# Latent attention: weight folds inside the query steps instead of in front of them

### Which function is being tuned?

```python
q_hk  = (hidden_q @ Wq.T).reshape(Bv, Sv, H, K)            # H = 16 heads, K = 128
q_big = jnp.einsum('bshk,hkq->bshq', q_hk, w_kc_q)         # 192 wide
q_big = _apply_rope(q_big, sin_q[None, :, None, :], cos_q[None, :, None, :])
kv_r  = _apply_rope(kv_c, sin_k[None], cos_k[None])        # 64 wide
q_r = jnp.einsum('bshq,hqr->bhsr', q_big, W_qr)
k_r = jnp.einsum('bld,hdr->bhlr', kv_r, W_kr)
scores = jnp.einsum('bhsr,bhlr->bhsl', q_r, k_r)
attn = jax.nn.softmax(scores, axis=-1)
ctx_c = jnp.einsum('bhsl,bld->bhsd', attn, kv_r)
ctx_lat = jnp.einsum('bhsd,hkd->bhsk', ctx_c, w_kc_kv)
out = ctx_lat.transpose(0, 2, 1, 3).reshape(Bv, Sv, H * K) @ Wo.T
```

### Which lines change?

Fold 0 stands before the steps; fold h+1 is computed at the end of step 2h, behind the three products of that step. All folds use bank 1, one region for each of their results. The query product has bank 0 alone, so the product of step s waits for ScalarE's copy of step s-1 (before: of step s-2). ScalarE now makes both copies of a fold, ahead of its query copy in each odd step, and VectorE none. The wait of the first 192-wide product for all folds is gone; the product with a fold waits for that fold. On the DMA queue, the loads of the folds of heads 8 to 15 come behind the loads of the tables, keys and values, each ahead of the query weights of the same heads.

```diff
@@ SyncE
-            for t in range(2, NA):
-                sp.wait_ge(xa["f"], (t - 1) * HI)
-                load_folds(t)
             for tab, src in ((kcosT, "rope_kcosT"), (ksinT, "rope_ksinT"), (kcosN, "rope_kcosN"), (ksinN, "rope_ksinN")):
                 sp.dma_start(tab[:], a[src]).then_inc(xb["tab"], 16)
             load_turned(0)
             load_values(0)
             for t in range(2, NA):
+                sp.wait_ge(xa["f"], (t - 1) * HI)
+                load_folds(t)
                 sp.wait_ge(xa["qb"], (t - 1) * (2 * HI))
                 load_queries(t)
@@ ScalarE
-            for h in range(H1):
+            def keep_fold(h):
+
                 act.wait_ge(xa["f"], h + 1)
-                act.activation(wp[:, h].rearrange("p c n -> p (c n)"), PS[0:QH, 4 + 2 * (h % 2), 0:2 * P], ACT.Copy).then_inc(xa["fe"], 1)
+                half_ = slice(DC * (h % 8 // 4), DC * (h % 8 // 4) + DC)
+                act.activation(wp[:, h].rearrange("p c n -> p (c n)"), PS[0:QH, 1, 0:2 * P], ACT.Copy).then_inc(xa["fe"], 1)
+                act.activation(w2p[half_, 4 * (h // 8) + h % 4, :], PS[half_, 1, 2 * P:2 * P + D], ACT.Copy).then_inc(xa["fd"], 1)
+            keep_fold(0)
             for s in range(2 * H1 + 3):
+                if s % 2 == 1 and s // 2 + 1 < H1:
+                    keep_fold(s // 2 + 1)
                 if s < 2 * H1:
                     act.wait_ge(xa["qh"], s + 1)
                     if s >= 2:
                         act.wait_ge(xa["qb"], s - 1)
-                    act.activation(qhk[:, s % 2], PS[:, s % 2, 0:HALF], ACT.Copy).then_inc(xa["qhe"], 1)
+                    act.activation(qhk[:, s % 2], PS[:, 0, 0:HALF], ACT.Copy).then_inc(xa["qhe"], 1)
@@ VectorE
-            for h in range(H1):
-                half_ = slice(DC * (h % 8 // 4), DC * (h % 8 // 4) + DC)
-                dve.wait_ge(xa["f"], h + 1)
-                dve.tensor_copy(w2p[half_, 4 * (h // 8) + h % 4, :], PS[half_, 5 + 2 * (h % 2), 0:D]).then_inc(xa["fd"], 1)
@@ TensorE
-            for h in range(H1):
+            def fold(h):
+
                 t, j, i = h // HI, (h // HI) % 2, h % HI
-                bq = 2 * (h % 2)
                 if i == 0:
                     pe.wait_ge(xl["ldf"][j], 64 * (t // 2 + 1))
-                if h >= 2:
-                    pe.wait_ge(xa["fe"], h - 1)
-                    pe.wait_ge(xa["fd"], h - 1)
+                if h >= 1:
+                    pe.wait_ge(xa["fe"], h)
+                    pe.wait_ge(xa["fd"], h)
                 for c in range(2):
-                    mm(PS[0:QH, 4 + bq, c * P:(c + 1) * P], wqrT[:, j, i, c, :], wkrT[:, j, i].rearrange("p a d -> p (a d)"),
+                    mm(PS[0:QH, 1, c * P:(c + 1) * P], wqrT[:, j, i, c, :], wkrT[:, j, i].rearrange("p a d -> p (a d)"),
                        start=True, stop=True)
                 half_ = slice(DC * (h % 8 // 4), DC * (h % 8 // 4) + DC)
-                mm(PS[half_, 5 + bq, 0:D], kckv[:, j, i], wohT[:, j, i], start=True, stop=True).then_inc(xa["f"], 1)
+                mm(PS[half_, 1, 2 * P:2 * P + D], kckv[:, j, i], wohT[:, j, i], start=True, stop=True).then_inc(xa["f"], 1)
+            fold(0)
             for s in range(2 * H1 + 2):
...
-                    if s >= 2:
-                        pe.wait_ge(xa["qhe"], s - 1)
+                    if s >= 1:
+                        pe.wait_ge(xa["qhe"], s)
                     for c in range(NC):
-                        last = mm(PS[:, s % 2, 0:HALF], wqhT[:, (h // HI) % 2, h % HI, c, :], hT[:, c, half(q)], start=(c == 0), stop=(c == NC - 1))
+                        last = mm(PS[:, 0, 0:HALF], wqhT[:, (h // HI) % 2, h % HI, c, :], hT[:, c, half(q)], start=(c == 0), stop=(c == NC - 1))
...
-                    elif u == 0:
-                        pe.wait_ge(xa["fe"], H1)
-                        pe.wait_ge(xa["fd"], H1)
...
                 u = s - 2
                 if u >= 0:
                     pe.wait_ge(xa["rr"], 2 * u + 2)
+                    if u % 2 == 0:
+                        pe.wait_ge(xa["fe"], u // 2 + 1)
...
+                if s % 2 == 0 and s // 2 + 1 < H1:
+                    fold(s // 2 + 1)
             end_stage(pe, ST_XA)
```

### What did one profiled run look like?

One profiled execution on the slowest core, in us unless ns is written; L12 is line 12 of the kernel. 1 busy time (PEld: TensorE's weight loads), 2 busy tenths in 40 slices (PEclk: granted clock), 3 DMA queues, 4 the chain that ended last, 5 costly groups with the idle time before them and its releaser, 6 DMA issues. The chain is left out here.

```text
span 1603.8 us, 20759 instructions
## 1 busy us (share of the span) xinstructions
PE 1484.3 (93%) x7316; PEld 1112.9 (69%) x7316; DVE 908.2 (57%) x1597; ACT 614.4 (38%) x1101; POOL 782.3 (49%) x605
## 2 busy tenths in 40 slices
PE   6898999899987999999999998978999998799998
PEld 4686466544444766766666665557988877699998
DVE  1653111235657686776777753567878773445454
ACT  2332121123332344344343443356666653233333
POOL 1850102025563797798888864057465541233332
PEclk7886999579997999999999999889999997799999
DMA  8004111440001110110110000200110001334441
GB/s 298 1 1 145 47 44 42 134 127 23 24 0 38 56 57 1 56 57 1 56 57 1 19 2 1 81 27 3 51 53 2 27 1 40 104 121 120 120 120 51
DMA packets 60317, 88.61 MB, mean 55 GB/s; under 512 B 7556, under 2 KB 44612, under 8 KB 60230
## 3 DMA queue, kind: packets, MB, share of 16 engines
q1 hardware_dynamic: 59206, 85.82, 16.7%
q0 software_dynamic: 1024, 1.64, 0.4%
HBM read 81.92 MB, written 5.41 MB: 54 GB/s over the span
## 5 line engine op out<-in xcount | busy, mean ns | idle before, releaser
L960 ACT ACTIVATE prob<-PS 121x800 f32<-121x800 f32 x192 | 157.9, 838 | 247.7 <-PE PS L1934 244.8
L1343 DVE TENSOR_REDUCE mx<-PS 128x1 f32<-128x482 f32 (+1 forms) x312 | 185.7, 650 | 42.2 <-PE PS L1914 41.3
L619 POOL TENSOR_TENSOR e_wl<-e_wf,e_wh 128x768 fp32r<-128x768 f32 x33 | 70.8, 2146 | 184.3 <-ACT e_wh L884 159.7
L696 POOL TENSOR_TENSOR hT<-hT,prob 121x800 f32<-121x800 f32 x56 | 109.0, 1947 | 66.6 <-ACT prob L960 64.7
L1913 PE MATMUL PS<-kth,qs 128*128 128x482 f32 (+1 forms) x312 | 128.3, 411 | 13.5 <-DVE kl L1336 5.8
L1949 PE MATMUL PS<-prob,kvn 121*64 121x400 f32 (+1 forms) x768 | 136.1, 503 | 0.9 <-ACT prob L960 0.9
L696 POOL TENSOR_TENSOR xc<-xc,prob 121x800 f32<-121x800 f32 x56 | 117.6, 2100 | 12.3 <-ACT prob L960 6.8
L1914 PE MATMUL PS<-kl,qm 66*128 66x482 f32 (+1 forms) x312 | 122.1, 391 | 0.0
L1931 PE MATMUL PS<-qs,kth 128*121 128x400 f32 (+1 forms) x384 | 110.9, 371 | 8.0 <-DMA qm<-nml 4.7
L1934 PE MATMUL PS<-qm,kl 66*121 66x400 f32 (+1 forms) x384 | 103.4, 351 | 0.0
L1949 PEld LDWEIGHTS PS<-prob,kvn 121*64 121x64 f32 (+1 forms) x768 | 52.3, 137 | 71.2 <-issue 68.9
(11 more groups left out here) (278 smaller groups left out, 3596.7 us busy)
## 6 DMA issues: line engine op xcount, KB each, us to landing
e_wb<-routing SPq DMA_DIRECT2D x32, 400.0 KB, 4.0
wgu<-in_L_ffn_gate_up_proj SPq DMA_DIRECT2D x8, 1024.0 KB, 13.8
krt<-in_ctx_T SPq DMA_DIRECT2D x8, 722.0 KB, 4.1
ksw<-in_ctx_Tswap SPq DMA_DIRECT2D x8, 722.0 KB, 5.7
wdn<-in_L_ffn_down_proj SPq DMA_DIRECT2D x8, 512.0 KB, 7.9
wq<-in_L_ffn_Wq SPq DMA_DIRECT2D x4, 1024.0 KB, 5.2
wo<-in_L_ffn_Wo SPq DMA_DIRECT2D x4, 1024.0 KB, 5.6
e_wf<-in_L_ffn_Wg SPq DMA_DIRECT2D x32, 128.0 KB, 2.2
```

The source lines that it names most:

```text
L619: pool.tensor_tensor(m["wl"][:, slot], m["wf"][:, slot], m["wh"][:, slot].bitcast(fp32), ALU.subtract).then_inc(ms["wlo"], 1)
L696: pool.tensor_tensor(acc, acc, prob[:, n % RING], ALU.add).then_inc(xb["ap"], 1)
L960: act.activation(prob[0:k, n % RING], PS[0:k, 2 * (n % 2):2 * (n % 2) + 2, 0:GC], ACT.Exp).then_inc(xb["ex"], 1)
L1343: dve.tensor_reduce(mx3[:, m, g:g + 1], PS[:, 4 + k % 3, 0:SEG[g][1]], AX.X, ALU.max).then_inc(xb["free"], 1)
```

### What were the times without the change?

| | before |
|---|---|
| median of three runs (lowest to highest) | 1608.36 us (1606.78 to 1617.46) |
| profiled execution, its own time / its span | 1605.54 us / 1603.8 us |
| mean granted TensorE clock | 0.931 |
| TensorE matmul busy in the span | 1484.3 us (93%) |
| VectorE / ScalarE / GpSimd busy | 908.2 / 614.4 / 782.3 us |

### What was expected?

The prediction took TensorE to bound the kernel, at a granted clock of 0.50 during the folds in front. Its terms, 34.2 - 2.1 - 16 + 3 - 1 - 3 = 15 us, gave 1593 us, between 1587 and 1604.

### Did it help?

About level: a run takes 0.45% less time than it did.

| | before | after |
|---|---|---|
| median of 20 runs each (lowest to highest) | 1603.97 us (1591.92 to 1623.33) | 1594.36 us (1584.5 to 1605.69) |
| ratio, 95% interval | | 0.9955 (0.9934 to 0.9976) |
| profiled execution, its own time / its span | 1605.54 / 1603.8 us | 1590.53 / 1588.8 us |
| mean granted TensorE clock | 0.931 | 0.944 |
| stage, first fold to first product of the next stage | 485.03 - 300.69 = 184.3 us | 473.13 - 296.83 = 176.3 us |

The kernel is 0.45% faster, 7.2 us of 1604 (3.8 to 10.6 by the interval). The spans differ by 15.0 us, but only 8.0 us of that lie in the stage that was changed: 3.9 us were there before the first fold (300.69 against 296.83), where nothing was changed, and 3.1 us come behind the stage.

A forecast was written before the change was run, and what follows sets the result against it.

The forecast's parts named there:

- the 16 folds in front cost 34.2 us: Stretch before the query stage: 16 folds, one every 2.14 us at clock 0.50, take 34.2 us, all on the path.
- fold 0 still costs 2.1 us: Start of the stage: fold 0 still runs first at the low clock, so 2.1 us of the front stretch remains.
- folds among the query products do not keep the clock down in the long run: Query steps: the fifteen moved folds run at the full clock, about 1.07 us each.
- the price of a fold in the steps: Query steps, TensorE already busy: each fold adds its own length, about 1.07 us, 15 x 1.07 = 16 us.
- switches between shapes: TensorE in the query steps: switching between products of other shapes may cost 0.1 us twice per fold, 3 us.
- the give-back: Every second query step: folds give GpSimd time for its rotation, taking back perhaps half of TensorE's 6.7 us wait, 3 us.
- only folds 0 and 1 meet the low clock: Start of the stage: fold 0 costs 2.1 us at the low clock, and fold 1 still meets it, 1 us.
- its risk: First query products: a fold between them holds the clock down longer, so little is gained, about 1605 us.
- The one bank for the query product: Query steps: it costs little, as two other products cover ScalarE's 504 ns copy.
- the way to slower: ScalarE, one bank: query and fold copies stand exposed in order, 32 x 0.5 + 15 x 0.8 = 28 us, ending at 1621 us.
- the sum: Whole change: the forecast gain, 34.2 - 2.1 - 16 + 3 - 1 - 3 = 15 us.

### Why the prediction came out on the right side, and where it was off

The kernel became 0.45% faster (ratio 0.9955, 0.9934 to 0.9976), mainly because fifteen of the 16 folds moved from a stretch in front, at half clock, into the query steps, where thirteen of them ran at full clock. In front a fold took 2.14 us at a granted clock of 0.50; in the steps the same instructions take 1.18 us at 1.00. TensorE's wait for GpSimd in the query steps did not shrink (6.7 us before, 6.8 us after), so none of the folds' work is hidden. With folds 1 to 15 left out of the changed kernel the stage takes 150.8 us in place of 176: they are all on the path. Of the 8.0 us that the stage gained in the trace, 1.5 us came not from the folds but from its last product, which ran at 1.00 instead of 0.50; that came in both profiles of either kernel, but two variants of the changed kernel ended at 0.50 (8.8 us in place of 7.4 us from the last product to the next stage), and why is open.

The prediction had 1593 us from 1608.4, 15 us less; the runs gave 7.2 us less, and the stage itself 8.0 us in the trace. That the measured 1594.4 us lie so near to 1593 is luck: the gain was half of the forecast, and the time before came out at 1604.0 us over 20 runs, 4.4 us under that of the first three. Point by point:

- The forecast was that the 16 folds in front cost 34.2 us, all on the path, and that fold 0 still costs 2.1 us. Both held: the folds stood 334.92 - 300.69 = 34.2 us in front, and fold 0 took 298.97 - 296.83 = 2.14 us.
- That folds among the query products do not keep the clock down in the long run held: from about 321 us on it was 1.00 to the end of the steps.
- The step that failed is the price of a fold in the steps. The prediction took half of 2.14 us (1.07), added 3 us in all for switches between shapes (0.2 us a fold), and took 3 us off since a fold would give GpSimd time in every second step. A fold took 1.18 us, the switches 0.20 us as forecast, and the give-back was nil: 1.38 us net for each in place of 1.07, and over the 13 folds at full clock 17.9 us in place of 13.9. Before, TensorE waited for the rotation only ahead of every second product with a fold; the fold stands in the stretch that did not wait (4.13 us before, 5.51 us with a fold), and the other still waits (4.38 us in both). With each fold put one step later, two steps still took 9.87 us: the wait moves to whichever stretch has no fold.
- The second step that failed: the prediction let only folds 0 and 1 meet the low clock. The clock rose, but fell again about 1 us behind TensorE's first wait of 1.70 us for GpSimd's rotation, and fold 2 and the products about it ran at 0.50: from the first to the second product with a fold it took 8.75 us, where a fold at full clock makes it 5.5 us. That is 3.2 us, and it came in both profiles of the changed kernel. With the folds one step later the first wait was 0.31 us, the clock did not fall, and the stage took 171.4 us (ratio to the kernel before 0.9895, 0.9858 to 0.9933), in part because the clock also rose sooner there. The prediction named as its risk a rise that a fold holds back; a clock that rises and falls again it did not have.
- The one bank for the query product and the copies moved to ScalarE cost the steady steps nothing, as the prediction had it: without folds two steps took 8.50 us, against 8.51 us before. So the way to slower that it named, query copies and fold copies exposed one after the other on ScalarE, did not come.

These two steps account for most of the difference in the stage: the forecast's 15.1 us less 4.0 us (13 folds at 0.31 us more) less 3.6 us (fold 2 with the products about it took 4.62 us more than the same stretch before, where the sum had 1.07 us) is 7.5 us. Two small terms of both signs bring it to 8.1 us, against 8.0 measured: the 1.5 us gained at the end of the stage, and 0.9 us lost up to the first product with a fold (29.1 us saved, where the sum had 34.2 - 2.1 - 1.07 - 1 = 30.0 us).

Why the clock stays low in front is shown only in part. With one full product (128 x 128 weights, 400 columns) behind each fold in front, it stayed at 0.50 for all of the 60 us, and the kernel was 1.5% slower. So one such product to a fold did not raise it; in the steps, where the clock stayed at 1.00, a fold has twelve of 400 columns beside it, two in each of the six products of two steps. Of TensorE's two speeds the Trainium skill ("TensorE: Matmul & The Clock Gate", Part 1: The HAM clock gate) says that the low one is the default and that activity releases it. The trace agrees on the two levels, 0.50 and 1.00; but the folds had TensorE busy for 8.00 of 8.00 us, by the profile, and did not release it, and here the measurement decides.

Why it fell again behind the first wait is not settled. Both profiles with a fall had a fold behind the first query product and then the wait. The same wait was followed by no fall where that fold was missing: in the kernel before (1.68 and 1.67 us, two profiles), with a full product behind each fold in front (1.66 us) and without folds 1 to 15 (1.69 us). With that fold in its place and the wait filled by two spare products there was no fall either, but in that profile the clock had also risen about 4.5 us sooner. A late rise is the rival that no run separates: in the two profiles with a fall the clock rose about 7.8 and 8.1 us after the first query product, in the other six profiles 1.0 to 4.6 us after it. The Trainium skill ("TensorE: Matmul & The Clock Gate", HAM oscillation) tells of a kernel that loses the clock in its waits between bursts of products, waits for transfers of some 3 to 5 us. The wait here was 1.70 us, shorter than those, and whether the fall behind it is of that kind is not shown.

### What carries over to other kernels?

Before work is moved off a stretch in front, read the granted clock of that stretch: up to half of what it costs there may be the clock, and that can be gained even where the work can't be hidden (here 2.14 us of a fold became 1.38 us). Put into steps that are already bound by the same engine, the folds were paid in full at the new place, with their switches between shapes (0.2 us on 1.18 us). A wait that alternated between steps was not a gap to be filled by work in every second step: in both orders tried it stood where the work did not. And watch the first steps of a pipeline: in both profiles of the changed kernel a single wait of 1.7 us there was followed by a fall of the clock that cost 3.2 us.

### What did the runs show of the hardware that was not expected?

TensorE was busy without a gap, by the profile, for 34 us of small folds at a granted clock of 0.50, and for 60 us with a full product of 1.63 us to every fold of 2.14 us, and in neither stretch did the clock rise; it rose about 3.3 and 4.6 us after the first of the query products in the two profiles of the kernel before, and about 1.0 us after it in the one with the full products. And a wait of 1.7 us was followed by a fall of the clock in two profiles of the changed kernel, and by none in four profiles of kernels with the folds in front or left out.
